# Rows split into halves and turned by DMA transposes instead of TensorE's, in a four-layer graph network

### Which function is being tuned?

```
x = _layernorm(x + L0(x, adj))      # h = x; per layer: m_l, m_r = h @ W_left.T, h @ W_right.T
                                    #   u = (h m_l^T, h m_r^T by triangle)/sqrt(384) ; attention = exp(u)*adj / rowsum
                                    #   h = relu(LN(attention @ (h @ W_lin.T + b)))
x = _layernorm(x + L1(x, adj, adj)) # q, k, v = x @ Wq.T, x @ Wk.T, x @ Wv.T + bv   (12 heads of 32)
                                    #   p = softmax(q k^T / sqrt(384) + adj + adj) ; out = (p v) @ Wo.T + bo
x = _layernorm(x + L2(x, adj))      # a = softmax(h h^T / sqrt(384)) * adj, row-normed; three projections hl, hs, hr
x = _layernorm(x + L3(x, adj))      # as L1, with adj once as the bias
```

### What was edited?

The input rows, Q and K, the probabilities and the attention output are split into halves as they lie, rows on partitions, and a DMA transpose from SBUF to SBUF on SyncE's queue turns the float16 halves. The PSUM jobs `I`, `X0` to `X3` of L1 and L3, and `T` are gone. (The transposes `T0` inside L0 and L2, and `X` of L2, stay on TensorE.) Q and K are projected with the nodes as the stationary operand. `qk_rows` is one buffer for the rows of `I`, Q and K of both attention layers. All turns are written out in place of the loop, and `WALK` and `PLACES` are new (not shown: both are lists of the same step names, with `.d`, `.dhi`, `.dlo` for the transposes).

```diff
-    "L1": ("I", "Q", "K", "V", "S0", "S1", "X0", "S2", "X1", "P0", "S3", "X2", "X3", "P1", "T", "Y"),
+    "L1": ("Q", "K", "V", "S0", "S1", "S2", "P0", "S3", "P1", "Y"),
...
+        qk_rows = sb("qk_rows", [P, 2, HEADS, P], F16)
+        stack = [sb("stack_q", [P, 2, HEADS, P], F16), sb("stack_k", [P, 2, HEADS, P], F16)]
+        hi_at, lo_at = ((0, 64), (0, 32)), (32, 64)
+        probs_hi = sb("probs_hi", [P, 2, HB * P], F16)
+        probs_lo = [both_halves(sc[:, c].rearrange("p h n -> p (h n)"))[:, 0:HB * P] for c in range(2)]
+        rows_lo = both_halves(row_a[:, :, :].rearrange("p g d -> p (g d)"))[:, 0:2 * D]
...
 # SyncE
-                elif part in ("stack_hi", "stack_lo"):
...
-                    for third in thirds:
-                        for r in range(4):
-                            sp.dma_start(stack[n][32 * third:32 * third + 32, r:HEADS:4, :],
-                                         src[32 * r:32 * r + 32, :, :]).then_inc(a_stacked[kind].sem, 16)
+                elif (job, part) == ("I", "d"):
...
+                    sp.wait_ge(nodes_lo[kind].sem, nodes_lo[kind].at(kind, "x", turn))
+                    dst = G[kind]["ht"] if kind in G else a_nodes
+                    sp.dma_start_transpose(dst[:, :, :, :, :].rearrange("p l g c n -> p (l g c) n"), nodes[kind])\
+                      .then_inc(moved.sem, 16)
+                elif part == "d":
...
+                    sp.wait_ge(ps.reader(kind, job), ps.read_by["V"].at(kind, job, turn))
+                    sp.dma_start_transpose(stack[n][:, :, :, :].rearrange("p g h n -> p (g h) n"),
+                                           qk_rows[:, :, :, :].rearrange("p g h n -> p (g h n)"))\
+                      .then_inc(qk_moved.sem, 16)
+                elif part in ("dhi", "dlo") and job != "T":
...
+                    if part == "dhi":
                         sp.wait_ge(a_hi[kind].sem, a_hi[kind].at(kind, job, turn))
+                        sp.dma_start_transpose(pt_hi[:, heads, :], probs_hi[:, c, :]).then_inc(hi_moved[c].sem, 16)
                     else:
+                        sp.wait_ge(a_lo[kind].sem, a_lo[kind].at(kind, job, turn))
+                        sp.dma_start_transpose(pt_lo[:, heads, :], probs_lo[c]).then_inc(lo_moved[c].sem, 16)
...
+                    sp.dma_start_transpose(pt_hi[:, 0:2 * C, :], probs_hi[:, 0, :]).then_inc(hi_moved[0].sem, 16)
...
+                    sp.dma_start_transpose(pt_lo[:, 0:2 * C, :], rows_lo).then_inc(rows_moved.sem, 16)
...
 # TensorE
                 elif job in ("Q", "K"):
-                    feature_projection(tile, f"{kind}_{job.lower()}", a_ht, full, turn)
+                    row_projection(tile, f"{kind}_{job.lower()}", a_ht, full, turn)
-                elif base == "X":
-
-                    pe.wait_ge(a_exp[kind].sem, a_exp[kind].at(kind, l, turn))
-                    for h in range(HB):
-                        mm = pe.transpose(tile[:, h * P:(h + 1) * P], sc[:, int(l) % 2, h, :], ident[:, :])
...
-                elif job == "T":
-                    transpose_rows(tile, row_a, full)
...
 # ScalarE
+                elif part == "hi" and job in ("Q", "K"):
...
+                    act.wait_ge(qk_moved.sem, qk_moved.ahead_of(kind, f"{job}.hi", turn))
+                    for at in hi_at[n]:
+                        for g_ in range(2):
+                            a = act.activation(qk_rows[:, g_, :, at:at + HD],
+                                               ps.tile(kind, job)[:, g_ * 512:g_ * 512 + D]
+                                               .rearrange("p (h d) -> p h d", d=HD), ACT.Copy,
+                                               scale=DESCALE / TEMPER if job == "Q" else DESCALE)
...
 # VectorE
+                elif part == "lo" and job in ("Q", "K"):
...
+                    for g in range(2):
+                        a = dve.scalar_tensor_tensor(qk_rows[:, g, :, lo_at[n]:lo_at[n] + HD],
...
+                                                     qk_rows[:, g, :, 0:HD], ALU.mult, ALU.subtract)
...
                 elif base == "X" and part == "lo":
 
+                    c = int(l) % 2
                     dve.wait_ge(a_hi[kind].sem, a_hi[kind].at(kind, job, turn))
-                    h0 = HB * (int(l) % 2)
-                    dve.tensor_tensor(pt_lo[:, h0:h0 + HB, :], heads_of(ps.tile(kind, job)),
-                                      pt_hi[:, h0:h0 + HB, :], ALU.subtract)\
-                       .then_inc(ps.reader(kind, job), 1)
+                    dve.tensor_tensor(probs_lo[c], sc[:, c].rearrange("p h n -> p (h n)"), probs_hi[:, c, :],
+                                      ALU.subtract).then_inc(a_lo[kind].sem, 1)
...
 # every engine
-            with pe.Fori(LOOP_START, PAIRS - LOOP_TURNS + 1, LOOP_TURNS) as reg:
-                for n in range(LOOP_TURNS):
-                    for step in steps_of(Turn(n, reg)):
-                        do(*step)
-            for n in range(PAIRS, TURNS):
+            for n in range(TURNS):
                 for step in steps_of(Turn(n)):
                     do(*step)
```

More of the change, by code:

```diff
@@ new lines @@
+    ----L3:P1 -L0:masks ----L3:P1.out ---L2:S1 ---L2:hl1 ----L3:T.hi ---L2:S1.max ---L2:S1.exp ----L3:T.lo --L1:Q.d
+    ----L3:xb --L1:K.hi ---L2:hl1.out ---L2:hr1 ----L3:T.dhi ----L3:T.dlo ---L2:S1.delta --L1:K.lo ---L2:S1.diag
+    ---L2:X1 --L1:xb ---L2:X1.mask ----L3:Y ---L2:hr1.out -L0:I.lo --L1:K.d ----L3:Y.res --L2:load -L0:I.d
+    ---L2:hs1 ----L3:Y.stats ---L2:hr1.bias --L1:S1 ---L2:hs1.out --L1:S1.add --L1:S1.max --L1:S0 ----L3:Y.root
+    ----L3:Y.shift --L1:S0.add --L1:S0.max ---L2:C1 -L0:mL0 ---L2:C1.ctx ---L2:C1.stats ---L2:C1.root --L1:S1.exp
@@ new lines @@
+    --L1:X1.hi ---L2:C1.center -L0:mL0.hi -L0:mR0 ----L3:Y.norm -L0:mL0.lo --L1:S0.exp --L1:S3 --L1:V --L1:X0.hi
+    ---L2:C1.apply --L1:X1.lo -L0:mR0.hi ---L3:load ---L2:F.res -L0:mR0.lo ----L3:store ---L2:F.stats --L1:X0.lo
+    ---L2:F.root -L0:U0 -L0:H0 ---L2:F.shift --L1:X1.dlo -L0:U0.mask --L1:V.out --L1:S3.add --L1:X1.dhi
+    ---L2:F.norm ---L3:I.hi --L1:X0.dlo -L0:U0.add -L0:U0.exp --L1:V.hi -L0:U0.adj ---L3:I.lo --L1:S2 -L0:H0.out
+    --L1:S3.max --L1:S3.exp --L1:X0.dhi ---L3:I.d --L1:V.lo --L1:S2.add --L1:S2.max --L1:X3.hi -L0:C0 -L0:C0.ctx
@@ new lines @@
+    --L1:P0 --L1:S2.exp ---L3:Q --L1:X3.lo --L1:X2.hi ---L3:V -L0:C0.stats -L0:C0.root --L1:X3.dhi --L1:X2.lo
+    -L0:C0.shift --L1:X3.dlo ---L3:Q.hi -L0:C0.norm --L1:P0.out --L1:X2.dhi --L1:X2.dlo -L1:load -L0:T0 -L0:T0.relu
+    -L0:T0.hi ---L3:Q.lo --L1:P1 --L1:P1.out --L1:T.hi ---L3:Q.d -L0:T0.lo ---L3:K -L0:mR1 -L0:mL1 ---L3:K.hi
+    --L1:T.dhi --L1:T.lo --L1:T.dlo ---L3:K.lo -L0:mR1.hi -L0:mR1.lo ---L3:K.d ---L3:V.out ---L3:V.hi --L1:Y
+    -L0:mL1.hi ---L3:V.lo -L0:mL1.lo --L1:Y.res -L0:U1 ---L3:S1 --L1:Y.stats ---L3:S1.add --L1:Y.root --L1:Y.shift
@@ L120 @@
+    -L1:I.hi --L2:X0.mask -L1:I.lo ---L3:S3.exp ---L3:X3.hi ---L3:S2.add L0:load ---L3:S2.max --L2:hs0 --L2:S0.diag
+    ---L3:X0.dhi --L2:hr0.bias -L1:I.d --L2:hs0.out --L2:C0 --L2:C0.ctx ---L3:P0 ---L3:S2.exp ---L3:X3.dhi -L1:Q
+    L0:I.hi ---L3:X2.hi --L2:C0.stats ---L3:X2.lo --L2:C0.root --L2:C0.shift ---L3:X3.lo --L2:C0.norm ---L3:P0.out
+    ---L3:X2.dhi -L1:Q.hi ---L3:X2.dlo -L1:Q.lo --L2:T0 --L2:T0.relu -L1:K ---L3:X3.dlo --L2:T0.hi --L2:T0.lo
 """
@@ L193, in until @@
             pairs = turn.k + back - other_back + (other <= place)
-            total += amount * (pairs if turn.reg is not None else min(max(pairs, 0), PAIRS))
+            total += amount * min(max(pairs, 0), PAIRS)
         return total
-    def value(self, count, turn):
-        return count if turn.reg is None else turn.reg * self.per_turn() + count
 class Signal(Counter):
@@ L207, in at, with ahead_of @@
     def at(self, kind, event, turn):
-        return self.value(self.until(kind, event, turn), turn)
+        return self.until(kind, event, turn)
+    def ahead_of(self, kind, step, turn):
+        n, back = WHERE[(kind, step)]
+        return sum(amount * min(max(turn.k + back - other_back + (other < n), 0), PAIRS)
+                   for _, _, other, other_back, amount in self.places)
 class Tiles:
@@ L234, in user_before @@
             pair = turn.before(back - users[n][1] - m // len(users))
-            if turn.reg is not None or 0 <= pair.k < PAIRS:
+            if 0 <= pair.k < PAIRS:
                 return other, other_job, pair
@@ L288, in graph_stack_kernel @@
         G = {kind: gnn_tiles(kind) for kind in ("L0", "L2")}
-        ht = {kind: (G[kind]["ht_hi"], G[kind]["ht_lo"]) for kind in G}
+        ht = {kind: [G[kind]["ht"][:, half] for half in range(2)] for kind in G}
         logits = G["L0"]["gated"][:, 0]
         G["L0"]["expu"] = logits
-        G["L2"]["expu"] = sb("expu", [P, 2, P])
         masks = sb("masks", [P, 2, 2, P])
+        adj0 = masks[:, 1]
         m_all = sb("m_all", [P, 4, C * T], F16)
@@ L297, in graph_stack_kernel @@
         h_s = sb("h_s", [P, 2, D])
[L300 to L308, removed]
```

(141 more changed lines are left out.)

217 lines of the change are left out of this document (75 added, 142 removed), and 23 rows, old and new, of tables (JOBS, LAST_READ, PLACES).

### What did one profiled run look like?

How to read it: one execution, slowest core, us unless ns; L and a number is a source line. 1 busy time by engine, 2 the same in 40 slices (tenths; PEclk the granted TensorE clock), 3 DMA queues, 4 the chain that set the end, 5 groups by cost and what they waited for, 6 DMA issues and landing times.

```text
span 3232.8 us, 74418 instructions
## 1 busy us (share of the span) xinstructions
PE 2984.8 (92%) x27392; PEld 2273.7 (70%) x27392; DVE 2485.5 (77%) x5398; ACT 1641.8 (51%) x3413; POOL 678.3 (21%) x654
## 2 busy tenths in 40 slices
PE   4699999999999999999999999999999999999974
PEld 3567777777777777777777777777777777777653
DVE  5478878878778877877877887887788788788753
ACT  4345555455455555545545555555555554555542
POOL 1112122212212221212221221222121222122110
PEclk7799999999999999999999999999999999999986
DMA  7111111111111111111111111111111111111100
GB/s 195 27 36 40 48 41 36 43 44 42 40 40 43 36 44 46 38 46 41 36 43 44 40 41 40 43 37 44 48 33 48 40 35 44 44 41 40 40 16 26
DMA packets 244187, 141.56 MB, mean 44 GB/s; under 512 B 29312, under 2 KB 243840, under 8 KB 243840
## 3 DMA queue, kind: packets, MB, share of 16 engines
q1 hardware_dynamic: 243840, 136.70, 16.3%
HBM read 48.50 MB, written 12.58 MB: 19 GB/s over the span
## 4 chain that ended last, share of the span: by engine, by line
PE 59%; DVE 17%; issue 16%; ACT 3%; DVEq 2%; POOL 1%; SPq 1%; DMA 0%; POOLq 0%; ACTq 0%
PE ps L569 42%; PE ps L697 4%; PE ps L600 4%; PE ps L746 3%; PE ps L686 2%; DVE pt_lo L1186 2%; PE ps L738 2%; DVEq L946 2%; DVE L_h_l L1051 1%; DVE L_h_l L1036 1%; DVE L_h_l L1016 1%; DVE L_neg_max L1165 1%; DVE L_small L943 1%; SPq L541 1%; POOL L_small L1312 1%
## 5 line engine op out<-in xcount | busy, mean ns | idle before, releaser
L889 ACT ACTIVATE sc<-sc,L_neg_max 128x128 f32<-128x128 f32 x1536 | 471.7, 390 | 388.5 <-DVE L_neg_max L1165 384.2
L569 PE MATMUL ps<-w_hi,L_ht_hi 128*128 128x384 f16 x1536 | 502.7, 327 | 0.3 <-ACT expu L879 0.3
L569 PE MATMUL ps<-w_lo,L_ht_hi 128*128 128x384 f16 x1536 | 502.3, 327 | 0.0
L569 PE MATMUL ps<-w_hi,L_ht_lo 128*128 128x384 f16 x1536 | 502.1, 327 | 0.0
L1312 POOL TENSOR_TENSOR L_small<-L_small,neg_half 128x2 f32<-128x2 f32 x192 | 144.9, 755 | 1676.0 <-DVE L_small L1233 866.2
L569 PE MATMUL ps<-L_ht_hi,w_hi 128*128 128x256 f16 x1152 | 318.5, 277 | 14.0 <-issue 6.8
L569 PE MATMUL ps<-a_ht_hi,w_hi 128*128 128x256 f16 x1152 | 315.9, 274 | 4.7 <-DVE a_ht_lo L981 4.7
L569 PE MATMUL ps<-L_ht_lo,w_hi 128*128 128x256 f16 x1152 | 318.3, 276 | 0.0
L569 PE MATMUL ps<-L_ht_hi,w_lo 128*128 128x256 f16 x1152 | 318.2, 276 | 0.0
L569 PE MATMUL ps<-a_ht_lo,w_hi 128*128 128x256 f16 x1152 | 315.8, 274 | 0.0
L569 PE MATMUL ps<-a_ht_hi,w_lo 128*128 128x256 f16 x1152 | 315.6, 274 | 0.0
(11 more groups left out here) (146 smaller groups left out, 7711.8 us busy)
## 6 DMA issues: line engine op xcount, KB each, us to landing
stack_q<-qk_hi SPq DMA_DIRECT2D x512, 48.0 KB, 1.9
stack_k<-qk_hi SPq DMA_DIRECT2D x512, 48.0 KB, 1.9
adj<-adj SPq DMA_DIRECT2D x128, 128.0 KB, 2.5
x<-x SPq DMA_DIRECT2D x32, 384.0 KB, 3.1
stack_q<-qk_lo SPq DMA_DIRECT2D x256, 48.0 KB, 1.9
stack_k<-qk_lo SPq DMA_DIRECT2D x256, 48.0 KB, 1.9
out<-x SPq DMA_DIRECT2D x32, 384.0 KB, 2.8
adjt<-adj_t SPq DMA_DIRECT2D x32, 128.0 KB, 2.9
```

What stands on the lines that cost most here:

```text
L569: mm = pe.matmul(tile, a(k), b(k), start=(k == 0 and n == 0), stop=(k == C - 1 and n == 2))
L889: e = act.activation(sc[:, b % 2, h, :], sc[:, b % 2, h, :], ACT.Exp, bias=neg_max[kind][:, b, h:h + 1])
```

### What were the times without the change?

| | before |
|---|---|
| time, median of 3 (us) | 3234.02 (3233.38 to 3238.06) |
| profiled execution: time, span (us) | 3234.49, 3232.8 |
| TensorE matmul, busy share of the span | 92% |
| VectorE, busy share | 77% |
| ScalarE, busy share | 51% |
| GpSimd, busy share | 21% |
| mean granted TensorE clock | 0.969 |
| DMA, mean GB/s | 44 |
| chain that ended last: TensorE, VectorE | 59%, 17% |

### What did the forecast say?

VectorE was to become the bound at 77.5 us busy a turn, just above TensorE's 74, with waits 83 to 86; 32 turns of 85 us plus 187 us of ends make 2907, predicted as 2900 us, range 2720 to 3300.

### What happened to the run time?

Change in run time: +3.4%.

The changed kernel takes 3345.16 us (3340.34 to 3348.69, 4 runs) beside 3236.03 us of the kernel before (3233.38 to 3238.06, 4 runs): ratio 1.0337, 95% interval 1.0319 to 1.0355. It is 109 us slower; 2900 us, within 2720 to 3300, was predicted.

A forecast was written before the change was run, and what follows sets the result against it.

The forecast's parts named there:

- The waits: Steady turn: with VectorE at 77.5 us busy just above TensorE's 74, waits should leave a turn at 83 to 86 us.
- the TensorE term: TensorE in a turn: transposes removed (6.2, 3.8, 1.6 us) and Q and K 6.0 less, 17.6 of 91.8 busy us.
- The differences: VectorE: 958 ns out of SBUF, 953 out of PSUM; Q and K's become two at 612, 1.1 us more a turn.
- The transposes: DMA queue: 8.65 MB a turn at 262 GB/s take 33 us, hidden within a turn.
- The strongest way to slower: SyncE's queue: in-order transposes at a third of the copies' rate take 99 us a turn, about 3350 us; slower 0.20.
- Writing the turns out: All turns written out in place of the loop: should cost little, no size given.

### Why was the prediction wrong?

**The main cause.** The change takes work from TensorE, and in the new kernel TensorE's work does not set the turn; VectorE does, with the steps that follow one another through it. With 96 matmuls a turn left out of the new kernel it took 3338 us for 3345; with the layer norms' statistics shortened on VectorE, 6.5 us a turn, it took 3210 us. What the change adds then shows in the time: the DMA transposes (40 us come back when they are cut to one block) and VectorE operations held up by GpSimd's long additions (63 us when those are cut, with what the additions cost on their own chains). Both at once give 97 us. The new kernel is 109 us behind the kernel before, and 159 us behind the kernel before with its turns written out, which the change also does; 62 of these 159 us are not divided by a run.

**The waits, which is the step that failed.** The prediction had VectorE as the new bound, 77.5 us busy in a turn, with 5.5 to 8.5 us of waits on top. VectorE was busy 81.1 us and idle 16.4. It had been idle 18.7 us a turn in the kernel before, and the prediction took most of that to be room that opens when TensorE, 96% busy, gets less to do. It did not open: in every kernel measured here VectorE idles 16 to 19 us a turn, with a third of the projections' matmuls left out of the new kernel too (16.0). No run shows which link of its chain keeps it there. From the kernel before with its turns written out to the new kernel VectorE's busy time rose by 5.2 us a turn (75.8 to 81.1) and the turn by 4.8 (92.7 to 97.5). VectorE's two longest waits in the new kernel, 500 to 2900 us (us in total, times, longest), are for ScalarE's high halves of Q and K and for the product with V:

```profile
DVE qk_rows L1033 <- ACT qk_rows L865: 89.9, 38, 4.8
DVE L_small L1274 <- PE ps L800: 72.0, 44, 2.7
```

**TensorE of the kernel before.** With its turns written out it was busy 98% of the time; with five of six transposes of the probabilities left out the time went up, from 3186 to 3219 us. VectorE's operations got 1.8 us a turn longer beside GpSimd's in that run, so it does not say what TensorE's work alone was worth; by estimate not above 0.7 us a turn of the 4.4 left out. A share of 98% was no proof of a bound: with less to do TensorE waited for VectorE's low halves, and some of its time went to a lower clock, 1.00 to 0.99 there, and 0.97 to 0.92 where the new kernel lost a third of its projections' matmuls.

**The size of the TensorE term.** 17.6 us a turn were to go from TensorE; its busy time fell by 6.2, from 90.8 to 84.6. Six of the 17.6 were Q and K, 108 matmuls of 256 columns at 273 ns against 72 of 384 at 326. Those means are durations, and matmuls overlap; the price is the distance from one start to the next. TensorE of the kernel before in order of time (start us, us):

```profile
1502.07 0.33 PE L569 MATMUL ps<-w_hi,L_ht_lo 128*128 128x384 f16 x1
1502.23 0.33 PE L569 MATMUL ps<-w_hi,L_ht_hi 128*128 128x384 f16 x1
1502.40 0.33 PE L569 MATMUL ps<-w_lo,L_ht_hi 128*128 128x384 f16 x1
...
1510.95 0.27 PE L569 MATMUL ps<-a_ht_lo,w_hi 128*128 128x256 f16 x1
1511.06 0.27 PE L569 MATMUL ps<-a_ht_hi,w_lo 128*128 128x256 f16 x1
1511.17 0.27 PE L569 MATMUL ps<-a_ht_hi,w_hi 128*128 128x256 f16 x1
```

Starts are 0.163 us apart for 384 columns and 0.11 for 256: a job of 18 takes 2.9 us, one of 27 takes 3.0, and nothing was saved. The 84 transposes start 0.11 us apart (six in 0.66 us), 9 us a turn in all. Of the 3 us between 9 and 6.2, some 1.7 are the clock, 0.97 for 0.99, by estimate; the rest is not divided. The Trainium skill (TensorE: Matmul & The Clock Gate, Part 2: What happens when you issue a matmul) says the same, that the gap between matmuls of a stream is one cycle a column while a single one takes longer by the filling and draining; from that, 384 columns at 2.4 GHz are 160 ns by estimate, and the trace agrees with 163.

**VectorE.** Its busy time was to rise by 1.1 us a turn and rose by 5.5. The differences kept their price (951 ns out of SBUF) and Q and K's halves cost 550 ns each instead of 612. Most of the rest, 3.4 us a turn, is operations of 2 or 12 columns that take 571 and 504 ns on average where they took 150 and 171. One of 1.75 us begins beside an addition of 1.80 us on GpSimd and ends with it, and when those additions are cut the means are 260 and 171 ns. The Trainium skill (SBUF — State Buffer, SBUF: two separate sides) has VectorE operations with two SBUF inputs and GpSimd operations that read SBUF exclude each other for a whole instruction; the trace agrees. The prediction priced the differences by their own time alone and put at nothing what they do to others: taken out of SBUF, the low half of the probabilities also holds up the power (the root of a variance) that every layer norm takes on GpSimd, 1.33 to 1.46 us beside it for 0.69 to 1.0 otherwise. That is about 3 us a turn on GpSimd, and what it costs in time no run shows.

**The transposes.** The DMA transposes were to take 33 us a turn of the DMA engines' time, hidden. Against the new kernel with every transpose cut to one block they moved 7.7 MB a turn in 44 us of the engines' time (104 less 25 GB/s, share 0.55 less 0.10, each times its turn), 176 GB/s. The Trainium skill (DMA: Bandwidth & Descriptors, Latency and other measured facts) gives 261 GB/s for one kernel; the measurement here is lower and decides. At 176 GB/s the 8.65 MB that they move in a turn take 49 us, an estimate, and still fit into a turn of 97 us. What they cost is waiting, mostly at Q and K, whose rows share a buffer and land 5.5 to 6.1 us after issue: cutting those alone gives 31 of the 40 us.

**The strongest way to slower.** The prediction's strongest way to slower named about 3350 us, outside its own range and close to 3345, by transposes that bound the turn at a third of the rate of the plain copies before (262 GB/s). That the number came out is luck: the transposes ran at two thirds of that rate, 176 GB/s, and with every transpose cut to one block the kernel still takes 3305 us.

**Writing the turns out.** This was said to cost little; alone in the kernel before it gives 51 us (3237 to 3186). So the other parts cost 159 us. Cutting the transposes and GpSimd's additions gives back 97 of them; some 62 are not divided between the new order, the added steps on ScalarE and VectorE, and the powers on GpSimd that the low halves hold up. Another order made the new kernel 53 us slower, so the order matters at this size, but no run puts the old one under the new code.

### What carries over to other kernels?

A busy share near 100% does not prove that an engine sets the time: leave out some of its work and look whether the time follows, and do the same for the next engine, before moving work away from the first. Price pipelined matmuls by the distance between their starts, not by their mean duration. An operation that keeps its own time when its input moves from PSUM to SBUF can still lengthen another engine's. When work moves, look at which operations of VectorE and GpSimd now fall together, since a stretched operation of two columns does not show among the costly groups unless its mean is compared with that of before.

### What did the runs show of the hardware that was not expected?

A VectorE operation on 128x2 elements took 1.75 us in place of 0.15 beside a GpSimd addition. With a larger pair the engine that began second lost: with VectorE 0.29 us ahead its addition on 128x768 took 0.96 us and GpSimd's 2.35; with GpSimd 0.26 us ahead VectorE's took 2.45 and GpSimd's 1.89. A GpSimd power on 128x2 took 0.69 to 0.70 us when it began beside VectorE operations that read PSUM, and 1.33 to 1.46 beside a difference of two operands in SBUF on 128x768.

Leaving out TensorE work lowered its granted clock (0.97 to 0.92), and busy time fell by 11.1 us a turn where 96 matmuls at 163 ns are 15.6. The 73.5 us left would be 69.7 at 0.97, an estimate, so the clock is 3.8 of the missing 4.5 us.

The end of the hardware loop of two turns cost about 3.7 us: in the loop most turns alternated between 93.8 and 97.5 us, and written out most take 93.4 (92.7 on average, with the shorter last ones).
